# Shared blocks two to four: rounding and one one-hot row on ScalarE, the chain of places in two pieces

## What was changed

In blocks 1 to 3 ACT itself writes `ht_hi` (a Copy behind each pair's GELU, `activations_high`), and DVE only subtracts (`activations_low`). The one-hot rows of the second choice are made on ACT as relu(1 - (iota - place)^2), by sixteen Square instructions of 128x128 and one Relu of 128x2048 (`last_rows_hot`, behind block 2's activations and split); `slot_table` waits for them too. DVE's order is written out: `places` is cut in three, `expert_counts` ahead of the outputs of block 1, `places` behind block 2's first two pairs, and the rest (`experts_of_blocks`, the columns, the first choice's rows) behind its last two and `split_x(3)`, ahead of the outputs of block 2. `gates_of` moves to block 3, behind `slots`.

```diff
@@ TensorE
                 pe.wait_ge(table_in, 1)
+                pe.wait_ge(rows_set, 1)
                 for k in range(TOPK):
...
@@ ScalarE
+            def activations_high(n, p):
+
+                if p == 0:
+                    act.wait_ge(y_full, n * BT + 1)
+                act.wait_ge(h_act, n * PAIRS + p + 1 + H0)
+                A(ht_hi[:, 2 * p:2 * p + 2, :], h_f[:, p], ACT.Copy).then_inc(h_his, 1)
+
+            def last_rows_hot():
+
+                act.wait_ge(c_pool, 18)
+                act.wait_ge(pos_ready, 1)
+                for t in range(TILES):
+                    last = A(squares[:, t, :], iota_r[:, :], ACT.Square, bias=pos_rf[:, t:t + 1])
+                last.then_inc(squares_set, 1)
+                act.wait_ge(squares_set, 1)
+                A(row_hot[:, TOPK - 1], squares[:, :, :], ACT.Relu, bias=1.0, scale=-1.0).then_inc(rows_set, 1)
...
                 for p in range(PAIRS):
                     hidden(n, par, p, biases, tiles)
+                    if high:
+                        activations_high(n, p)
...
             for n in range(1, FIRST):
-                block_of(n, n % 2, None, (1, 1) if n == FIRST - 1 else None)
+                block_of(n, n % 2, None, (1, 1) if n == FIRST - 1 else None, high=n < FIRST - 1)
+                if n == 2:
+                    last_rows_hot()
@@ VectorE
+            def activations_low(n, p):
+
+                pair = slice(2 * p, 2 * p + 2)
+                dve.wait_ge(h_his, (n - 1) * PAIRS + p + 1)
+                V.tensor_tensor(ht_lo[:, pair, :], h_f[:, p], ht_hi[:, pair, :].bitcast(FP32), ALU.subtract).then_inc(h_ready, 1)
...
-                V.tensor_scalar(pos_q[:, :, :], pos[:, :, :], 7, None, ALU.logical_shift_right)
+                link(V.tensor_scalar(pos_q[:, :, :], pos[:, :, :], 7, None, ALU.logical_shift_right))
+                V.tensor_scalar(pos_rf[:, :], pos_r[:, TOPK - 1, :], -1.0, None, ALU.mult).then_inc(pos_ready, 1)
...
-            jobs = {1: places, 2: both_hot, 3: slots}
-            for n in range(1, FIRST - 1):
-                block_of(n, n % 2, biases_of(n), job=jobs[n])
+
+            def shared_out(n):
+                dve.wait_ge(biases_set, biases_of(n))
+                for i in range(BT):
+                    outputs(n, n % 2, i)
                 add_shared(n, n % 2)
+
+            for p in range(PAIRS):
+                activations_low(1, p)
+            split_x(2)
+            expert_counts()
+            shared_out(1)
+            activations_low(2, 0)
+            activations_low(2, 1)
+            places()
+            activations_low(2, 2)
+            activations_low(2, 3)
+            split_x(3)
+            experts_of_blocks()
+            columns_hot()
+            rows_hot()
+            shared_out(2)
+            for p in range(PAIRS):
+                activations_low(3, p)
+            split_x(4)
+            slots()
+            gates_of()
+            shared_out(3)
```

More of the change, by code:

```diff
@@ L248, in build @@
         pos_q = sb("pos_q", [P, TOPK, TILES], mybir.dt.uint32)
+        pos_rf = sb("pos_rf", [P, TILES])
         iota_r = sb("iota_r", [P, P])
@@ L263, in build @@
         col_hot = table.enter_context(nc.sbuf_tensor("col_hot", [P, TOPK, TILES, QS], FP32R))
+        squares = table.enter_context(nc.sbuf_tensor("squares", [P, TILES, P], FP32))
         table.close()
@@ L336, in build @@
         blocks_ready = sem("blocks_ready")
+        pos_ready = sem("pos_ready")
+        squares_set = sem("squares_set")
+        rows_set = sem("rows_set")
+        h_his = sem("h_his")
         table_in = sem("table_in")
@@ L1176, in hidden, with block_of @@
                 last.then_inc(h_act, 1)
-            def block_of(n, par, biases, following=None, next_x=True, tiles=BT, next_tiles=BT):
+            def activations_high(n, p):
[11 more added lines that the diff above has]
+                A(row_hot[:, TOPK - 1], squares[:, :, :], ACT.Relu, bias=1.0, scale=-1.0).then_inc(rows_set, 1)
+            def block_of(n, par, biases, following=None, next_x=True, tiles=BT, next_tiles=BT, high=False):
                 if following:
@@ L1525, in choices, with expert_counts @@
                 V.tensor_tensor(both[:, :, :], chosen[:, 0], chosen[:, 1], ALU.add).then_inc(counts_in, 1)
-            def places():
+            def expert_counts():
                 V.memset(cum[0][:, 0, :], 0.0)
@@ L1566, in places @@
                 link(V.tensor_tensor(odd_at[:, :], odd_at[:, :], odd_min[:, :], ALU.add))
+            def places():
                 V.tensor_tensor(far[:, :, :], slot[:, :, :], far_from[:, :].unsqueeze(1).to_broadcast([P, TILES, NE]), ALU.is_ge)
@@ L1580, in places, with experts_of_blocks @@
                 V.tensor_scalar(pos_r[:, :, :], pos[:, :, :], P - 1, None, ALU.bitwise_and)
-                V.tensor_scalar(pos_q[:, :, :], pos[:, :, :], 7, None, ALU.logical_shift_right)
+                link(V.tensor_scalar(pos_q[:, :, :], pos[:, :, :], 7, None, ALU.logical_shift_right))
+                V.tensor_scalar(pos_rf[:, :], pos_r[:, TOPK - 1, :], -1.0, None, ALU.mult).then_inc(pos_ready, 1)
+            def experts_of_blocks():
                 link(V.tensor_tensor(passed[:, :, :], end[:, :].unsqueeze(1).to_broadcast([P, BLOCKS, NE]),
@@ L1592, in places, with columns_hot @@
                 V.tensor_scalar(block_e[:, :], block_f[:, :], float(NE - 1), None, ALU.min).then_inc(blocks_ready, 1)
[L1594 to L1598, removed]
+            def columns_hot():
                 dve.wait_ge(c_pool, 18)
@@ L1607, in first_hot, with rows_hot @@
                                     from_end[:, k, :].unsqueeze(2).to_broadcast([P, TILES, QS]), ALU.mult)
[L1608 to L1617, removed]
+            def rows_hot():
+                V.tensor_tensor(row_hot[:, 0], pos_r[:, 0, :].unsqueeze(2).to_broadcast([P, TILES, P]),
+                                iota_r[:, :].unsqueeze(1).to_broadcast([P, TILES, P]), ALU.is_equal).then_inc(table_in, 1)
             def slots():
```

## The program it belongs to

```python
x = x + tanh(g_xattn[0]) * attention(layernorm(x), ctx, mask, ...)
# then, on layernorm(x), 2048 rows of 256:
shared = new_gelu(xf @ Wfc_s + bfc_s) @ Wproj_s + bproj_s
probs = softmax(xf @ Wr)
topk_p, topk_i = top_k(probs, 2)
gate = topk_p / sum(topk_p), put at topk_i
for e in range(8):
    routed += (new_gelu(xf @ Wfc[e] + bfc[e]) @ Wproj[e] + bproj[e]) * gate[:, e:e+1]
x = x + tanh(g_ffn[0]) * (shared + routed)
```

## The kernel as it stood

| what | before |
|---|---|
| median of the runs | 566.97 us |
| the profiled execution's own time, and its span | 569.66 us, 567.9 us |
| busy: PE, DVE, ACT | 518.3 us (91%), 466.4 us (82%), 372.8 us (66%) |
| granted TensorE clock, mean | 0.973 |
| first instruction of `places` on DVE | 228.11 us |
| second layer of block 2 begins on PE (L986) | 241.89 us |
| `slot_table` begins on PE (L1033) | 255.66 us, takes 3.64 us |
| `outputs` and `add_shared` of block 1 on DVE | 239.15 to 240.60 us |
| one split of a pair on DVE | `ht_hi` 0.42 us, `ht_lo` 0.69 us, 1.06 us from pair to pair |
| two activations of 128x128 on ACT, of 128x256 | 0.62 us (mean of one 0.364), 0.84 us |
| `rows_turned_hi` on ACT, Copy 128x512 | 0.60 us |

### Profiler output for the unedited kernel

The page is one execution under the profiler, slowest core; times in us unless marked ns, Lnnn a source line. Parts: engine busy times, 40 slices in busy tenths (PEclk is TensorE's granted clock), DMA queues, the critical chain, the costliest instruction groups (busy, mean ns, idle before and its releaser), DMA issues.

```text
span 567.9 us, 13263 instructions
## 1 busy us (share of the span) xinstructions
PE 518.3 (91%) x4255; PEld 471.8 (83%) x4255; DVE 466.4 (82%) x1111; ACT 372.8 (66%) x1143; POOL 145.6 (26%) x178
## 2 busy tenths in 40 slices
PE   5678898998979989799999999999999999999993
PEld 4566476676667679799999999999999999999993
DVE  4665677877886789997899989998999899988588
ACT  2378788888897963213777867787787577765330
POOL 2300000000000012002154545455365445532100
PEclk9879899999998999979999999999999999999997
DMA  7876521237211111180467778677785677661653
GB/s 206 262 166 182 179 61 41 68 91 241 60 35 41 38 39 38 39 296 20 158 198 250 253 211 288 205 250 257 223 284 196 229 227 240 218 195 38 204 170 102
DMA packets 72094, 92.32 MB, mean 163 GB/s; under 512 B 11637, under 2 KB 59381, under 8 KB 71797
## 3 DMA queue, kind: packets, MB, share of 16 engines
q1 hardware_dynamic: 67829, 81.71, 45.6%
q0 software_dynamic: 3936, 9.71, 5.9%
q10 hardware_dynamic: 288, 0.39, 0.3%
HBM read 72.27 MB, written 12.24 MB: 149 GB/s over the span
## 4 chain that ended last, share of the span: by engine, by line
PE 54%; issue 33%; DVE 9%; ACT 1%; DMA 1%; POOL 1%; POOLq 0%; SPq 0%; DVEq 0%; ACTq 0%
PE scores L971 22%; PE products_pv L986 11%; PE turned L986 11%; PE misc L971 7%; DVE X L1696 2%; PE turned L957 1%; DVE pj_lo L1438 1%; DMA w<-in_L_xattn_Wv_dram 1%; DVE ht_lo L1460 1%; DVE ht_hi L1454 1%; DVE fc_lo L1316 1%; ACT h_f L1174 1%; PE misc L1033 1%; POOL q_rows L411 1%; PE scores L768 0%
## 5 line engine op out<-in xcount | busy, mean ns | idle before, releaser
L1077 ACT ACTIVATE prob<-scores,negmax 128x154 f32<-128x154 f32 x256 | 97.4, 400 | 28.5 <-DVE negmax L1268 27.8
L1174 ACT ACTIVATE h_f<-scores,b_now 128x256 f32<-128x256 f32 (+1 forms) x186 | 73.6, 447 | 63.5 <-PE scores L971 44.5
L971 PE MATMUL scores<-rows_turned_hi,fc_hi 128*128 128x256 f32 (+1 forms) x372 | 104.2, 280 | 1.2 <-DVE fc_lo L1316 1.1
L971 PE MATMUL scores<-rows_turned_lo,fc_hi 128*128 128x256 f32 (+1 forms) x372 | 103.7, 279 | 0.0
L971 PE MATMUL scores<-rows_turned_hi,fc_lo 128*128 128x256 f32 (+1 forms) x372 | 103.7, 279 | 0.0
L1107 ACT ACTIVATE pj_hi<-raw_pj 128x512 fp32r<-128x512 f32 x100 | 60.3, 628 | 47.4 <-PE turned L986 46.6
L1268 DVE TENSOR_REDUCE negmax<-scores 128x2 f32<-128x308 f32 x128 | 59.1, 472 | 35.3 <-PE scores L844 34.3
L1460 DVE TENSOR_TENSOR ht_lo<-h_f,ht_hi 128x512 fp32r<-128x512 f32 (+1 forms) x124 | 78.0, 629 | 3.4
L986 PE MATMUL products_pv<-pj_hi,ht_hi 128*128 128x256 f32 x248 | 72.5, 292 | 4.2 <-DVE ht_lo L1460 4.0
L971 PEld LDWEIGHTS scores<-rows_turned_hi,fc_hi 128*128 128x128 f32 x372 | 70.4, 189 | 2.6 <-issue 2.6
L971 PEld LDWEIGHTS scores<-rows_turned_hi,fc_lo 128*128 128x128 f32 x372 | 70.6, 190 | 0.0
(11 more groups left out here) (214 smaller groups left out, 1392.8 us busy)
## 6 DMA issues: line engine op xcount, KB each, us to landing
raw_pj<-in_L_ffn_Wproj_dram SPq DMA_DIRECT2D x46, 512.0 KB, 5.1
raw_fc<-in_L_ffn_Wfc_dram SPq DMA_DIRECT2D x23, 1024.0 KB, 5.2
q_rows<-q_hi SPq DMA_DIRECT2D x56, 64.0 KB, 2.0
vs<-v_blocks SPq DMA_DIRECT2D x4, 640.0 KB, 4.8
z_of_choice<-z_rows SPq DMA_DIRECT2D x4, 640.0 KB, 7.5
X<-in_x_dram SPq DMA_DIRECT2D x8, 256.0 KB, 4.7
x_rows<-y SPq DMA_DIRECT2D x8, 256.0 KB, 2.1
raw_fc<-in_L_ffn_Wfc_s_dram SPq DMA_DIRECT2D x2, 1024.0 KB, 5.9
```

What stands on the lines that cost most here:

```text
L971: last = mm(h_bank[p][:, c * BN:c * BN + tiles * P], w[:, k, hid], xx[:, k, 0:tiles * P], start=k == 0 and i == 0, stop=k == KC - 1 and i ...
L1077: last = A(prob[:, n, h * KV:(h + 1) * KV], s_bank[(g * UNITS + u) % S_BANKS][:, (h - h0) * KV:(h - h0 + 1) * KV], ACT.Exp, bias=negmax[:, ...
L1174: last = A(h_f[:, p, c, 0:tiles * P], h_bank[p][:, c * BN:c * BN + tiles * P], ACT.Gelu_apprx_tanh, bias=b1_now[:, par, 2 * p + c:2 * p + ...
```

## Expected

PE was taken to bound this stretch except at block 2's second layer; 6.5 us lost there, less waits of 0.5 and 0.7, gave 5.3: 566.97 - 5.3 = 561.7 us, with 559.8 to 565 eight times in ten.

## Measured

Change in run time: -0.43%.

The changed kernel took 565.76 us (median of 20 runs, 562.29 to 568.33); the kernel before, run beside it 20 times, took 568.46 us (565.3 to 571.32). The ratio is 0.9957, 95% interval 0.9937 to 0.9977: some 2.4 us faster, where 5.3 us were forecast. (Each ratio here is an estimate from all runs of a comparison and not the quotient of the two medians, which differ by 2.7 us.) The profiled execution took 566.54 us, with a span of 564.8 us and a mean granted clock of 0.975.

A forecast was written before the change was run, and what follows sets the result against it.

The forecast's parts named there:

- TensorE's wait in block 2 and the half clock behind it: Second layer of block 2: the 3.96 us wait for the first `ht_lo` and clock 0.50 behind it lose 6.5 us.
- the wait of 0.5: Block 2's second layer: pair 2 comes at 241.2, PE wants it at 240.7; too short to take the clock down.
- The forecast of VectorE's schedule: DVE from `expert_counts` to the table's operands: block 1's outputs end at 235.9, pair 2 comes at 241.2, row set at 250.1.
- ScalarE's Squares and Relu: ACT's added work for the slot table, priced from 128x128 and 128x512 instructions: ends near 247.1, before DVE.
- The product over the table: Slot table on PE: wanted at 249.3 to 249.7, operands ready at 250.1, so some 0.7 us of waiting.
- The step that failed: Behind the changed waits: 0.5 us too short to lower the clock, and nothing later with slack to swallow the 5.3 us gain.
- The sum's first term: ACT's waits for PE, 12.76 us ahead of block 3's activations against 6.28 ahead of block 2's: 6.5 us lost.
- The forecast's starting point: Whole kernel before the change: 566.97 us, from which the 5.3 us gain was taken.

## Afterwards

### Why the direction was right and the size too large

**What carries the gain: TensorE's wait in block 2 and the half clock behind it. This was right.** The kernel before let TensorE wait 3.96 us at the second layer of block 2 (the third block of 256 rows), because VectorE did the whole chain that turns counts into places first, and the clock stood at 0.50, its 1.2 GHz level, from 240.6 to 247.4 us. With the chain cut in three pieces the wait is 0.36 us (0.5 was forecast), the clock stays at 1.00, and block 2 takes 12.19 us in place of 18.33: 6.1 us less, where 6.5 less the wait of 0.5 were forecast. This is the main cause of the measured gain. Both halves of the change are needed. With ScalarE rounding and making one set of one-hot rows, but VectorE in its old order, block 2 still took 18.45 us and the kernel 568.73 us against 570.04 for the kernel before. With VectorE's new order, but nothing moved to ScalarE, the wait came back at the slot table (2.61 us, block 3 21.19 us), and the kernel took 571.3 us.

**The forecast of VectorE's schedule was right, in part by luck.** The places, the third and fourth pair, the columns and one set of rows were priced from single instructions to end at 250.1 us, and ended there. ScalarE's Squares and Relu took 4.79 and 1.92 us and ended at 247.7 us where 247.1 was forecast, ahead of VectorE. The product over the table waited 0.2 us at most, where 0.7 was forecast. Both waits came out short in part because TensorE was itself later than forecast: in this execution block 0 began at 204.49 us where it had begun at 204.22, and block 1 took 12.20 us where it had taken 11.80. No run shows that the change caused either, and of the three traces of the changed kernel one has block 1 at 11.80 us.

**The step that failed: that nothing of the lower clock would come back.** The prediction took only waits as a danger to the clock, judged the short ones harmless, and had no term in its sum for a lower clock. But the clock was at 0.50 from 253.7 to 257.1 us: it fell as the 32 matmuls of the slot table ended, although TensorE had no gap of more than 0.3 us there. Each of these matmuls streams 40 columns, at 0.11 to 0.12 us from one start to the next, the pace of those with 256. The fall cost 1.6 to 1.7 us: block 3 took 16.93, 16.83 and 16.85 us in three traces of four with this table, and 15.23 in the fourth. It does not need the weights' transfers: with these asked for after the table the clock fell with the DMA share at 0.00. With each matmul writing 240 columns, in some 3.9 us for the whole table, it did not fall in either of two traces (15.37 and 15.30 us). So the thin work of the table is the likely trigger, but this is argued and not shown. In each trace the clock changes only at moments of an even grid that lies elsewhere in each execution. In the three falls such a moment came 0.3 us or less ahead of the table's end; in the narrow trace without a fall the nearest was 1.3 us off, in the two wide ones 1.0 and 0.4 us. So only one wide trace comes near to testing the width. On one chip the wide table was ahead by 1.6 us in the median (562.96 against 564.54), with overlapping intervals. The Trainium skill, "TensorE: Matmul & The Clock Gate", section "What's actually happening", has the gate follow how busy the array has been and lets its sampling run free of the kernel's start. On the second point the traces agree: the grid of the clock's changes lies differently in each execution, and the fall came in three of four. The first is not shown for this fall: the profile has TensorE busy throughout the table (3.70 of 3.70 us in the trace with the late weights). In the three traces that keep the long wait in block 2, and the narrow table, the clock never fell there (block 3 15.10 to 15.11 us). The grid's moments lay some 1.7 us off the table's end in these, which fits the same reading; no run moved them to test it.

**The sum's first term came from one execution.** The 6.5 us that block 2 loses were read from a trace in which the half clock lasted long. In a second trace of the same kernel block 2 took 17.19 us, not 18.33, and with a wide table in the kernel before 17.46; in those executions 0.9 to 1.1 us less stood there to be won. The half clock lasted 3.4 us in each of these two, and 6.8 us in the first. Over blocks 0 to 4 the two traces of the kernel before took 72.64 and 71.83 us, the three of the changed kernel 68.62, 67.01 and 68.31: 4.3 us between their means, where 5.3 was forecast.

**What is left is within the noise outside the change.** The change moved 4.3 us in its blocks, and the whole kernel 2.4, 3.6 and 4.9 us by three ratios (0.9957, 0.9937, 0.9914, the first with the most runs). Weighted by their intervals they come to some 3.2 us (an estimate). The attention ahead, the same code in every kernel run here, lasted from 200.11 to 204.49 us, with none to two falls of the clock in it besides the one that every trace has near its start, and the kernel before timed against itself gave 1.0030 with an interval from 1.0004 to 1.0055. Behind block 4, too, the changed kernel took 0.4 us more in the mean of its traces (291.63 against 291.26). That is wide enough for the difference; whether the change also shifts the attention's falls was not settled. The forecast's starting point moved as well: 566.97 us was the median of three runs, and 20 runs gave 568.46. The miss of 4.1 us in absolute time (565.76 against 561.7) is 1.5 us of this and 2.6 us of gain that did not come.

### What to carry to other kernels

When a wait of TensorE goes, what the lower clock adds behind it goes too, so price both; but read the half clock's length from two or three executions, as here it made 17.2 or 18.3 us of the same block. Suspect a run of matmuls with few columns much as you would a wait: here the clock fell at the end of one in three traces of four, with the engine "busy" throughout, and six times the columns cost some 0.1 us. One trace with the fall or without it says little, as the clock changes at other moments of the program in each execution. Before you cut a chain on a helper engine, follow its whole queue to the next hand-over: cutting alone moved the wait from block 2 to the slot table, and only with work taken off the engine was there a gain.

### What the hardware showed beyond that

Matmuls of 128x256 ran at two paces at a granted clock of 1.00: block 1, free of waits, took 11.80 us in some traces and 12.20 us in others, of the same kernel too (before: 11.80 and 12.20; after: 12.20, 12.20 and 11.80). Within each trace, too, stretches at some 0.113 us from one start to the next alternate with stretches at some 0.118 us. No cause was found.

A matmul of 40 columns and one of 240 take nearly the same time when each needs its own 128x128 weights: in the changed kernel 32 of them took 3.75 to 3.84 us with 40 columns and 3.87 to 3.88 us with 240, in the kernel before 3.64 and 3.77 us.
